# The hidden tensor between two convolution stages: stored and loaded by eight channels instead of four

## The chip, the cores and the metric

The kernel runs on the eight cores of one Trainium2 chip. Each core takes one of the eight images of the batch, with the same weights; no core reads what another wrote. The time is the device time in microseconds of the slowest core, and a figure for a kernel is the median over several executions.

## The reference, cut to what matters

```python
# x: (8, 64, 256, 256) float32; D = 64, C = 256, P = 8
x = conv(x, w_in, 1x1) + b_in                      # 64 -> 256 channels
xp = x cut into 8 x 8 patches
xp = irfft2(rfft2(xp) * fft_filter)                # one filter for each channel
x = conv(x, w_dw, 7x7, groups=C, 'SAME') + b_dw    # depthwise
x = gelu(x)                                        # exact form
x = conv(x, w_out, 1x1) + b_out                    # 256 -> 64 channels
```

Everything is float32. The circular filter within a patch and the 7x7 convolution after it are both linear, so for each channel they make one map from a patch of 8 x 8 pixels to 14 x 14 pixels (the "composite").

## The kernel before, in words

A core's image is worked as 16 strips of 16 rows. A block is 16 rows by 8 columns, 128 pixels, one pixel in each of the 128 partitions; a strip has 32 blocks (BX = 32). float32 operands are split in two parts (`hi` and `lo`) that TensorE multiplies with three matmuls in place of one.

**Stage 1, `conv_in_beside_composites` (L70 to L396).** For each strip `u`, TensorE makes h for all 256 channels, with pixels in the partitions (L238, L239). ScalarE and VectorE each put one half of the strip's blocks from PSUM into `hs[u % 2]` (`put_pair`, L304 to L314): strips with an even number go into `h_first`, those with an odd number into `h_last`, both [128 partitions, 256 channels, 32 blocks]. SyncE stores a finished strip to DRAM in eight pieces of 32 channels, spread over the sets of the next strip (`store`, L182 to L188); `put_pair` of strip u waits until all eight pieces of strip u - 2 are stored (L311). The last strip isn't stored: it stays in `h_last`. Between the sets, units of work make the composites of all channels (L253 to L276), which go to DRAM through `stage` (L216). SyncE also loads two strips of x ahead (`load`, L174).

**Layout of h in DRAM (L804).** `hidden` is [64 groups, 128 pixels, 15 strips, 4 channels, 32 blocks]. For one group, each partition's 15 strips are one run of 7680 bytes. A store of one piece writes, for each partition, eight runs of 4 x 32 floats = 512 bytes. A load of one group (`load_h`, L513) is one DMA of 128 x 7680 bytes, 960 KB.

**Stage 2, `composites_applied_then_conv_out`, the channels' loop (L554 to L684 and L704 to L782).** The loop runs over 256 channels, in 64 groups of `GRP` = 4. `h` is [128, 2 slots, 16 strips, 4 channels, 32 blocks]; for each group

- SyncE loads the 15 stored strips into a slot. `load_h(k)` waits until VectorE has made the `lo` of all channels of group k - 2 (L515).
- GpSimd copies the sixteenth strip of the group's channels from `h_last` into the same slot (`put_last`, L706 to L711, 128 columns), and then makes the small `elo_under` (L725).
- VectorE makes, for each channel, `hi` = h + bias (L768), `lo` (L776) and two copies by halves, `beside` and `low` (L777, L781). In channels 0 and 2 of a group it also makes `elo`, the low part of the next group's composites (L736). At a group's first channel it waits for the load and for GpSimd's copy (L759, L760).
- ScalarE makes the high part `ehi` of the composites two groups ahead (L659), the other two halves of `low` and `beside` two channels ahead (L651), and the gelu out of PSUM into `g` (L682), which has two slots of four channels; at a group's first channel it waits until the stores of the group before last have landed (L678, L679).
- TensorE does 18 matmuls a channel (L616), with three slots of `hi`, `lo`, `low`, `beside`, and four PSUM buffers.
- SyncE stores `g`: the 16 pixels 24 to 39 (`DIRECT`) go with one DMA a channel to the tile `direct` (L524), the other 24 and 88 rows to DRAM (L529).

The order on SyncE is written out (L554 to L570): for group k, first `load_h(k + 2)`, then `load_e(k + 4)` (three DMAs, 476 KB), then the stores of group k, each of which waits for its gelu. Ahead of the loop stand `load_h(0)`, the biases, `load_e(0)`, `load_h(1)`, `load_e(1)` to `load_e(3)` and the weights of the last convolution.

**Stage 3, the last convolution (L577 to L587, L621 to L642, L686 to L702, L784 to L795).** It takes `direct` and 60 loads of gelu from DRAM, writes y into a part of `h_last`, and stores it. The tile `direct` is [128, 2, 16 pixels, 16, 33]; its second half (channels 128 to 255) is first written by the store of channel 128.

Of the kernel before, what the change touches and what calls it, by code (L numbers as in the profile page):

```python
# [24 lines left out]
F32 = mybir.dt.float32  # L25
# [11 lines left out]
GRP = 4  # L37
BANK = 512
DMA = 16
# [30 lines left out]
def conv_in_beside_composites(nc, sems, x, w_in_t, filt_t, wdw_t, cos_c, tap_c, e_dram, h_dram, h_last):  # L70
# [10 lines left out]
    C = w_in_t.shape[1]  # L81
# [49 lines left out]
    with ExitStack() as ctx:  # L131
# [41 lines left out]
        def _(sp):  # L173
# [8 lines left out]
            def store(u, piece):  # L182
                for done in ev:
                    sp.wait_ge(done, (u + 1) * SETS // 2)
                c0, c1 = piece * C // PIECES, (piece + 1) * C // PIECES
                sp.dma_start(h_view[u, :, c0 // GRP:c1 // GRP, :],
                             hs[u % 2][:, c0:c1, :].rearrange("p (g j) b -> p g (j b)", j=GRP)
# [211 lines left out]
def composites_applied_then_conv_out(nc, sems, b_in_r, b_dw_r, e_dram, h_dram, h_last, w_out_t, b_out_c, g_dram, y):  # L399
# [9 lines left out]
    GROUPS, _, STORED, _, BX = h_dram.shape  # L409
    BY = STORED + 1  # L410
    C, D = w_out_t.shape
    W = y.shape[2]
# [29 lines left out]
    with ExitStack() as ctx:  # L442
# [4 lines left out]
        bias = o.sbuf("bias", [D, 1])  # L447
        direct = o.sbuf("direct", [128, KH, DIRECT, TY - 1, TX])
# [8 lines left out]
        h = n.sbuf("h", [128, 2, BY, GRP, BX])  # L457
# [6 lines left out]

        yb = h_last[0:2 * D].rearrange("p c b -> p (c b)")[:, 0:(TY - 1) * W].rearrange("p (t w) -> p t w", w=W)
        ps = o.psum("ps", [128, BUFS, 2 * BANK])
        b_loaded = n.sem("b_loaded")
        e_loaded = [n.sem(f"e_loaded{i}") for i in range(E_SLOTS)]
        h_loaded, h_put = [n.sem(f"h_loaded{i}") for i in range(2)], n.sem("h_put")
# [19 lines left out]
        block = ctx.enter_context(nc.Block())  # L489

# [9 lines left out]
        def _(sp):  # L500
# [12 lines left out]
            def load_h(k):  # L513

                wait(sp, h_lo, GRP * (k - 1))  # L515
                sp.dma_start(h[:, k % 2, 0:STORED].rearrange("p y j b -> p (y j b)"),
                             h_dram[k].rearrange("p y j b -> p (y j b)")).then_inc(h_loaded[k % 2], DMA)
# [36 lines left out]
            load_h(0)  # L554
# [10 lines left out]
            for k in range(GROUPS):  # L565
                if k + 2 < GROUPS:
                    load_h(k + 2)
                if k + E_SLOTS + 1 < GROUPS:
                    load_e(k + E_SLOTS + 1)
                store_g(k)  # L570
# [134 lines left out]
        def _(pool):  # L705
            def put_last(k):  # L706

                wait(pool, h_lo, GRP * (k - 1))

                wait(pool, e_under, 2 * (k - 1))  # L710
                nc.gpsimd.tensor_copy(h[:, k % 2, STORED], h_last[:, k * GRP:(k + 1) * GRP, :]).then_inc(h_put, 1)  # L711
# [4 lines left out]
            for k in range(GROUPS):  # L716
                if k + 1 < GROUPS:
                    put_last(k + 1)
                pool.wait_ge(h_put, min(k + 2, GROUPS))
# [10 lines left out]
        def _(dve):  # L730
# [24 lines left out]
            for c in range(C):  # L755
                k, j = divmod(c, GRP)
                if j == 0:

                    dve.wait_ge(h_loaded[k % 2], DMA * (k // 2 + 1))  # L759
                    dve.wait_ge(h_put, k + 1)  # L760
# [106 lines left out]
```

## Time and profile before

| | us |
|---|---|
| median of 3 executions | 1369.69 |
| lowest and highest | 1366.28, 1381.23 |
| profiled execution, time | 1363.37 |
| profiled execution, span of the slowest core (7) | 1361.6 |
| spans of all cores | 1343.5 to 1361.6 |

The profile is of one execution, on its slowest core. Its span is from the first to the last instruction of that core; the execution's own time is 1.8 us longer. All times in the rows are microseconds from the start of the span, unless marked ns. PE is TensorE's matmuls, PEld its weight loads, DVE is VectorE, ACT ScalarE, POOL GpSimd, SPq the queue of SyncE that issues the DMAs.

### The profile page before, as it was taken

The page shows a single profiled execution, that of the slowest core. Times are in us where ns is not written, and L with a number is a line of the kernel's source. Part 1 is how long each engine was busy: PE and PEld are TensorE (multiplying, and loading weights), DVE is VectorE, ACT ScalarE, POOL GpSimd, SP SyncE. Part 2 cuts the span into 40 slices and gives each one's busy share as a digit, 9 for nine tenths or more (in the row PEclk, how much of TensorE's full clock was granted, in tenths as well). Part 3 has the DMA queues.
Part 4 walks back from the last instruction along what each step waited for, and adds up shares of the span by engine and source line. Part 5 has one row for each costly group of instructions (what it writes and reads, how often), then busy time and mean ns, then how long its engine had stood idle before and what let it go on. Part 6 is the DMA issues. An engine that isn't in the chain of part 4 may idle for free.

```text
span 1361.6 us, 23444 instructions; the slowest of 8 cores (1343.5 to 1361.6 us)
## 1 busy us (share of the span) xinstructions
PE 1219.4 (90%) x8464; PEld 1089.8 (80%) x8464; DVE 1076.9 (79%) x1672; ACT 989.0 (73%) x1390; POOL 111.6 (8%) x197
## 2 busy tenths in 40 slices
PE   2999999999965999999989999989999978887776
PEld 2999999999965989898989999989999944433332
DVE  4657666676756989888989998988998969998887
ACT  2546555555635888878978887878888868887775
POOL 0000000000001111111112111111111100000000
PEclk9878887778876888788878887878887878998999
DMA  8499999899976988898989988889898679999994
GB/s 181 94 277 263 245 272 286 208 288 257 265 214 163 262 230 248 235 229 241 262 231 254 259 244 236 262 231 239 242 265 242 186 239 340 328 330 324 325 314 124
DMA packets 257240, 338.07 MB, mean 248 GB/s; under 512 B 14860, under 2 KB 199782, under 8 KB 250086
## 3 DMA queue, kind: packets, MB, share of 16 engines
q1 hardware_dynamic: 257126, 336.57, 88.6%
q8 instruction: 69, 1.13, 0.4%
q14 instruction: 45, 0.37, 0.1%
HBM read 174.77 MB, written 153.09 MB: 241 GB/s over the span
## 4 chain that ended last, share of the span: by engine, by line
DMA 29%; DVE 26%; PE 7%; issue 4%; ACT 3%; SPq 1%; ACTq 0%
DMA sp_h<-hidden 24%; DVE sp_lo L776 7%; DVE sp_hi L768 5%; DMA y<-h_last 5%; PE out_ps L616 4%; PE out_ps L631 3%; DVE sp_beside L777 3%; DVE sp_elo L736 3%; DVE h_last L795 3%; DVE out_graw L792 3%; DVE sp_low L781 3%; ACT out_ghi L699 2%; DMA sp_eraw<-composites 1%; DVE out_direct L792 1%; SPq L510 0%
## 5 line engine op out<-in xcount | busy, mean ns | idle before, releaser
L616 PE MATMUL out_ps<-sp_hi,sp_ehi 128*128 128x272 f32 (+1 forms) x1024 | 322.1, 315 | 48.9 <-DVE sp_low L781 48.9
L616 PE MATMUL out_ps<-sp_hi,sp_elo 128*128 128x272 f32 (+1 forms) x1024 | 316.9, 309 | 0.0
L616 PE MATMUL out_ps<-sp_lo,sp_ehi 128*128 128x272 f32 (+1 forms) x1024 | 316.6, 309 | 0.0
L616 PEld LDWEIGHTS out_ps<-sp_hi,sp_ehi 128*128 128x128 f32 x1024 | 224.7, 219 | 60.8 <-DVE sp_low L781 31.0
L651 ACT CAST sp_low<-sp_hi 64x512 fp32r<-64x512 f32 x256 | 164.5, 643 | 91.5 <-DVE sp_hi L768 85.8
L616 PE MATMUL out_ps<-sp_low,sp_ehi 128*48 128x238 f32 (+3 forms) x1024 | 227.6, 308 | 0.0
L616 PEld LDWEIGHTS out_ps<-sp_lo,sp_ehi 128*128 128x128 f32 x1024 | 227.1, 222 | 0.0
L616 PEld LDWEIGHTS out_ps<-sp_hi,sp_elo 128*128 128x128 f32 x1024 | 224.4, 219 | 0.0
L631 PE MATMUL out_ps<-out_ghi,out_w_parts 128*64 128x512 f32 x512 | 173.5, 422 | 50.6 <-DVE out_graw L792 41.6
L776 DVE SCALAR_TENSOR_TENSOR sp_lo<-sp_h,sp_b_in,sp_hi 128x512 fp32r<-128x512 f32 x256 | 192.2, 751 | 4.6
L682 ACT ACTIVATE sp_g<-out_ps,sp_b_dw 128x561 f32<-128x561 f32 x256 | 186.1, 727 | 8.9 <-PE out_ps L616 5.1
L768 DVE TENSOR_SCALAR sp_hi<-sp_h,sp_b_in 128x512 fp32r<-128x512 f32 x256 | 130.0, 508 | 68.0 <-DMA sp_h<-hidden 55.1
L238 PE MATMUL in_psx<-in_w_hi,in_xsplit 128*128 128x256 f32 x512 | 155.8, 330 | 22.5 <-DVE in_xsplit L354 15.5
L631 PEld LDWEIGHTS out_ps<-out_ghi,out_w_parts 128*64 128x64 f32 x512 | 65.2, 143 | 131.1 <-DVE out_graw L792 84.2
L651 ACT CAST sp_beside<-sp_hi 64x512 fp32r<-64x512 f32 x256 | 163.4, 638 | 0.0
L616 PE MATMUL out_ps<-sp_beside,sp_elo_under 128*48 128x238 f32 (+1 forms) x512 | 159.6, 312 | 0.0
L792 DVE TENSOR_TENSOR out_graw<-out_graw,out_ghi 128x1024 fp32r<-128x1024 f32 x112 | 136.3, 1227 | 23.6 <-ACT out_ghi L699 22.2
L239 PE MATMUL in_psx<-in_w_lo,in_xsplit 128*128 128x256 f32 x512 | 145.9, 310 | 0.0
L616 PEld LDWEIGHTS out_ps<-sp_low,sp_ehi 128*48 128x48 f32 x1024 | 139.0, 137 | 0.2
L238 PEld LDWEIGHTS in_psx<-in_w_hi,in_xsplit 128*128 128x128 f32 x512 | 115.5, 226 | 25.0 <-issue 17.9
L702 ACT ACTIVATE h_last<-out_ps,out_bias 64x512 f32<-64x512 f32 x64 | 82.3, 1286 | 51.4 <-PE out_ps L631 38.3
L239 PEld LDWEIGHTS in_psx<-in_w_lo,in_xsplit 128*128 128x128 f32 x512 | 116.1, 227 | 0.0
(68 smaller groups left out, 2037.3 us busy)
## 6 DMA issues: line engine op xcount, KB each, us to landing
sp_h<-hidden SPq DMA_DIRECT2D x64, 960.0 KB, 11.6
out_graw<-gelu SPq DMA_DIRECT2D x54, 1056.0 KB, 14.0
gelu<-sp_g SPq DMA_DIRECT2D x64, 726.0 KB
hidden<-in_h_first SPq DMA_DIRECT2D x64, 512.0 KB, 5.0
hidden<-h_last SPq DMA_DIRECT2D x56, 512.0 KB, 6.7
sp_eraw<-composites SPq DMA_DIRECT2D x128, 196.0 KB, 7.1
in_xs<-x SPq DMA_DIRECT2D x32, 512.0 KB, 8.5
y<-h_last SPq DMA_DIRECT2D x16, 1024.0 KB, 12.9
```

What stands on the lines that cost most here:

```text
L238: pe.matmul(out, lhs, real(whi[:, :]), start=True, stop=False)
L239: mm = pe.matmul(out, lhs, real(wlo[:, :]), start=False, stop=True)
L616: mm = pe.matmul(bank[0:reached, r0 + dy - t0:r1 + dy - t0, 0:cols], real(e.rearrange("p y x -> p (y x)")), real(v[:, c % V_SLOTS, r0:r1, ...
L631: mm = pe.matmul(y_ps[0:D, q % NB].rearrange("p (t c) -> p t c", c=BX), real(w_parts[:, f, a]), real(v[:, f]), start=i == 0, stop=i == len ...
L651: done = act.copy(real(t[64:128, c % V_SLOTS, :, PAD:PAD + BX]), src)
L682: act.activation(g[:, k % 2, j], ps[:, c % BUFS, AT:AT + TY * TROW].rearrange("p (t c) -> p t c", c=TROW)[:, :, 0:TX], ACT.Gelu, bias=b_dw ...
L702: act.activation(dst, src, ACT.Identity, bias=bias[:, 0:1]).then_inc(y_out[0], 1)
L736: dve.tensor_tensor(real(elo[:, k % E_SLOTS, :, dx, :, 0:cols]), comp, ehi[:, k % E_SLOTS, :, dx, 0:BLK_Y, 0:cols], ALU.subtract).then_inc ...
L768: dve.tensor_scalar(real(big), src, in_bias, None, ALU.add).then_inc(h_hi, 1)
L776: dve.scalar_tensor_tensor(real(rest), src, in_bias, big, ALU.add, ALU.subtract).then_inc(h_lo, 1)
L777: dve.tensor_copy(real(beside[0:64, slot, :, 2 * PAD:2 * PAD + BX]), hi[64:128, slot, :, inside]).then_inc(lower_dve, 1)
L792: dve.tensor_tensor(real(window(q)), window(q), ghi[:, q % HI_SLOTS], ALU.subtract).then_inc(g_lo, 1)
```

## The change

h goes to DRAM and comes back by groups of eight channels (`HGRP` = 8). `hidden` is [32, 128, 15, 8, 32]: a store of a piece writes four runs of 1024 bytes for each partition, and a load is one DMA of 128 x 15,360 bytes, 1920 KB. All else keeps its groups of four.

A slot of h is now as large as the two before it. In the loop's first half (channels 0 to 127) there are three slots: `h_own`, and two that lie on the second half of `direct`, which is not written until channel 128. In the second half there are two: `in_last`, which is the part of `h_last` that holds channels 0 to 127 of the last strip, and `h_own`. The load of the sixteenth group of eight (channels 128 to 135) into `in_last` waits for GpSimd's copies of groups 0 to 15. Group 0 is loaded with two DMAs of four channels each, with semaphores of their own. SyncE issues a load of h at every second group of four: two groups of eight ahead in the first half, one ahead in the second. GpSimd copies the last strip by 256 columns at every second group.

```diff
+HGRP = 8
-                sp.dma_start(h_view[u, :, c0 // GRP:c1 // GRP, :],
-                             hs[u % 2][:, c0:c1, :].rearrange("p (g j) b -> p g (j b)", j=GRP)
+                sp.dma_start(h_view[u, :, c0 // HGRP:c1 // HGRP, :],
+                             hs[u % 2][:, c0:c1, :].rearrange("p (g j) b -> p g (j b)", j=HGRP)
                              ).then_inc(h_stored[u % 2], DMA)
...
+    HALF = H_GROUPS // 2
+    H_SLOTS = 3
...
+        lent = Stage(nc, sems, mem, "lent")
+        lent.sbuf("kept", [128, DIRECT, TY - 1, TX])
+        h_lent = lent.sbuf("h", [128, 2, BY, HGRP, BX])
+        mem.close()
         direct = o.sbuf("direct", [128, KH, DIRECT, TY - 1, TX])
...
-        h = n.sbuf("h", [128, 2, BY, GRP, BX])
+        h_own = n.sbuf("h", [128, BY, HGRP, BX])
...
+        h_slots = [(h_own[:], h_lent[:, 0], h_lent[:, 1])[k % H_SLOTS] for k in range(HALF)]
+        h_slots += [(in_last, h_own[:])[k % 2] for k in range(HALF, H_GROUPS)]
...
+        def free_from(k):
+            return HGRP * (k - H_SLOTS + 1 if k < HALF else k - 1)
...
             def load_h(k):
-                wait(sp, h_lo, GRP * (k - 1))
-                sp.dma_start(h[:, k % 2, 0:STORED].rearrange("p y j b -> p (y j b)"),
-                             h_dram[k].rearrange("p y j b -> p (y j b)")).then_inc(h_loaded[k % 2], DMA)
+                if k == HALF:
+                    sp.wait_ge(h_put, HALF)
+                else:
+                    wait(sp, h_lo, free_from(k))
+                sp.dma_start(h_slots[k][:, 0:STORED].rearrange("p y j b -> p (y j b)"),
+                             h_dram[k].rearrange("p y j b -> p (y j b)")).then_inc(h_loaded[k % H_SLOTS], DMA)
...
-            load_h(0)
+            for j in range(0, HGRP, GRP):
+                sp.dma_start(h_slots[0][:, 0:STORED, j:j + GRP].rearrange("p y j b -> p y (j b)"),
+                             h_dram[0][:, :, j:j + GRP].rearrange("p y j b -> p y (j b)")
+                             ).then_inc(h_loaded[0] if j else h_early, DMA)
...
             for k in range(GROUPS):
-                if k + 2 < GROUPS:
-                    load_h(k + 2)
+                kh, odd = divmod(k, HGRP // GRP)
+                if not odd:
+                    if kh + 2 <= HALF:
+                        load_h(kh + 2)
+                    elif HALF < kh + 1 < H_GROUPS:
+                        load_h(kh + 1)
...
             def put_last(k):
-                wait(pool, h_lo, GRP * (k - 1))
-                wait(pool, e_under, 2 * (k - 1))
-                nc.gpsimd.tensor_copy(h[:, k % 2, STORED], h_last[:, k * GRP:(k + 1) * GRP, :]).then_inc(h_put, 1)
+                wait(pool, h_lo, free_from(k))
+                wait(pool, e_under, 2 * (k - 1) * (HGRP // GRP))
+                nc.gpsimd.tensor_copy(h_slots[k][:, STORED], h_last[:, k * HGRP:(k + 1) * HGRP, :]).then_inc(h_put, 1)
...
-                if k + 1 < GROUPS:
-                    put_last(k + 1)
-                pool.wait_ge(h_put, min(k + 2, GROUPS))
+                if k % (HGRP // GRP) == 0 and k // (HGRP // GRP) + 1 < H_GROUPS:
+                    put_last(k // (HGRP // GRP) + 1)
+                    pool.wait_ge(h_put, k // (HGRP // GRP) + 2)
...
-                if j == 0:
-                    dve.wait_ge(h_loaded[k % 2], DMA * (k // 2 + 1))
-                    dve.wait_ge(h_put, k + 1)
-                src = h[:, k % 2, :, j, :]
+                kh, jh = divmod(c, HGRP)
+                if c == 0:
+                    dve.wait_ge(h_early, DMA)
+                    dve.wait_ge(h_put, 1)
+                elif c == GRP:
+                    dve.wait_ge(h_loaded[0], DMA)
+                elif jh == 0:
+                    dve.wait_ge(h_loaded[kh % H_SLOTS], DMA * (kh // H_SLOTS + 1))
+                    dve.wait_ge(h_put, kh + 1)
+                src = h_slots[kh][:, :, jh, :]
...
-    h_dram = nc.dram_tensor("hidden", [C // GRP, 128, BY - 1, GRP, BX], F32).ap()
+    h_dram = nc.dram_tensor("hidden", [C // HGRP, 128, BY - 1, HGRP, BX], F32).ap()
```

## Rows read from the trace of the kernel before

**Rows 1.** The page: busy us, share, instructions; the last chain by line.
```profile
PE 1219.4 (90%) x8464; PEld 1089.8 (80%) x8464; DVE 1076.9 (79%) x1672; ACT 989.0 (73%) x1390; POOL 111.6 (8%) x197
...
DMA sp_h<-hidden 24%; DVE sp_lo L776 7%; DVE sp_hi L768 5%; DMA y<-h_last 5%; PE out_ps L616 4%; PE out_ps L631 3%; DVE sp_beside L777 3%; DVE sp_elo L736 3%; DVE h_last L795 3%; DVE out_graw L792 3%; DVE sp_low L781 3%; ACT out_ghi L699 2%; DMA sp_eraw<-composites 1%; DVE out_direct L792 1%; SPq L510 0%
```
**Rows 2.** Span and clock: the slowest core, the other die.
```profile
core 7: 1361.6 us, clock 0.825
die 0 (median of its cores): 1349.3 us, clock 0.961
```
**Rows 3.** Stretches: us; PE, PEld, DVE, ACT, POOL busy; clock, DMA, GB/s.
```profile
130.00:230.00 100.00, 96.19 (x821) 95.10 (x821) 68.94 (x83) 58.73 (x82) 0.00 (x0) 0.80 1.04 268
...
540.00:640.00 100.00, 93.63 (x665) 90.48 (x664) 84.55 (x167) 81.97 (x129) 15.23 (x27) 0.80 0.87 235
...
940.00:1040.00 100.00, 98.92 (x719) 96.73 (x718) 90.62 (x175) 86.72 (x137) 17.63 (x30) 0.81 0.90 246
...
424.00:440.00 16.00, 15.74 (x105) 15.53 (x106) 15.36 (x31) 14.09 (x21) 1.82 (x4) 0.74 0.46 108
```
**Rows 4.** Waits on core 7: us in total, times, longest.
```profile
DVE sp_hi L768 <- DMA sp_h<-hidden: 55.1, 44, 4.0
...
ACT in_h_first L313 <- DMA hidden<-in_h_first: 25.3, 7, 5.2
DVE in_h_first L313 <- DMA hidden<-in_h_first: 23.9, 7, 5.1
...
PEld in_psx L238 <- ACT in_h_first L313: 7.1, 6, 2.7
...
PE in_psx L238 <- DVE in_h_first L313: 6.4, 6, 2.5
...
ACT sp_g L682 <- DMA gelu<-sp_g: 0.3, 1, 0.3
```
**Rows 5.** VectorE in order of time: start, us, what, idle before.
```profile
430.99 0.55 DVE L768 TENSOR_SCALAR sp_hi<-sp_h,sp_b_in 128x512 fp32r<-128x512 f32 x1
...
967.45 0.61 DVE L768 TENSOR_SCALAR sp_hi<-sp_h,sp_b_in 128x512 fp32r<-128x512 f32 x1
...
977.47 0.49 DVE L768 TENSOR_SCALAR sp_hi<-sp_h,sp_b_in 128x512 fp32r<-128x512 f32 x1 [0.22 <-DMA sp_h<-hidden]
...
1086.21 0.49 DVE L768 TENSOR_SCALAR sp_hi<-sp_h,sp_b_in 128x512 fp32r<-128x512 f32 x1 [0.34 <-PE out_ps L616]
```
**Rows 6.** The loads of h, L516.
```profile
DMA to landing us min/median/max: 5.8/11.6/15.4
```
**Rows 7.** DMA packets, MB, share: from 130, from 1110, from 400 us.
```profile
q1 hardware_dynamic: 95204, 52.23, 100.7%
...
DMA packets 23263, 73.52 MB, mean 320 GB/s; under 512 B 1200, under 2 KB 15536, under 8 KB 16560
...
q1 hardware_dynamic: 23252, 73.38, 96.8%
...
sp_h<-hidden SPq DMA_DIRECT2D x1, 960.0 KB, 6.8
```
**Rows 8.** The loop's start in order of time, ScalarE.
```profile
421.19 1.35 ACT L659 CAST sp_ehi<-sp_eraw 128x704 fp32r<-128x704 f32 x2 [3.04 <-DMA sp_eraw<-composites]
```
**Rows 9.** SyncE's DMA issues around one group.
```profile
966.55 0.34 SPq L516 DMA_DIRECT2D sp_h<-hidden  x1
968.57 2.33 SPq L510 DMA_DIRECT2D sp_eraw<-composites  x3
...
973.58 1.06 SPq L529 DMA_DIRECT2D gelu<-sp_g  x2
...
976.39 0.34 SPq L516 DMA_DIRECT2D sp_h<-hidden  x1
```
**Rows 10.** The page's DMA issues: KB each, median us to landing.
```profile
sp_eraw<-composites SPq DMA_DIRECT2D x128, 196.0 KB, 7.1
...
sp_eraw<-composites SPq DMA_DIRECT2D x64, 84.0 KB, 10.2
```

More of the change, by code:

```diff
@@ L399, in composites_applied_then_conv_out @@
 def composites_applied_then_conv_out(nc, sems, b_in_r, b_dw_r, e_dram, h_dram, h_last, w_out_t, b_out_c, g_dram, y):
-    GROUPS, _, STORED, _, BX = h_dram.shape
+    H_GROUPS, _, STORED, _, BX = h_dram.shape
     BY = STORED + 1
     C, D = w_out_t.shape
+    GROUPS = C // GRP
+    HALF = H_GROUPS // 2
+    H_SLOTS = 3
     W = y.shape[2]
@@ L447, in composites_applied_then_conv_out @@
         bias = o.sbuf("bias", [D, 1])
+        mem = ExitStack()
+        lent = Stage(nc, sems, mem, "lent")
+        lent.sbuf("kept", [128, DIRECT, TY - 1, TX])
+        h_lent = lent.sbuf("h", [128, 2, BY, HGRP, BX])
+        mem.close()
         direct = o.sbuf("direct", [128, KH, DIRECT, TY - 1, TX])
@@ L465, in composites_applied_then_conv_out @@
         yb = h_last[0:2 * D].rearrange("p c b -> p (c b)")[:, 0:(TY - 1) * W].rearrange("p (t w) -> p t w", w=W)
+        in_last = h_last[:, 0:C // 2, :].rearrange("p c b -> p (c b)").rearrange("p (y j b) -> p y j b",
+                                                                               j=HGRP, b=BX)
+        h_slots = [(h_own[:], h_lent[:, 0], h_lent[:, 1])[k % H_SLOTS] for k in range(HALF)]
+        h_slots += [(in_last, h_own[:])[k % 2] for k in range(HALF, H_GROUPS)]
         ps = o.psum("ps", [128, BUFS, 2 * BANK])
@@ L468, in composites_applied_then_conv_out @@
         e_loaded = [n.sem(f"e_loaded{i}") for i in range(E_SLOTS)]
-        h_loaded, h_put = [n.sem(f"h_loaded{i}") for i in range(2)], n.sem("h_put")
+        h_loaded = [n.sem(f"h_loaded{i}") for i in range(H_SLOTS)]
+        h_early, h_put = n.sem("h_early"), n.sem("h_put")
         raw_zero, zero = n.sem("eraw_zero"), n.sem("zero")
```

## The prediction

> **What bounds the kernel now.** I read, in this order: the page's busy rows and its chain, the cores' spans and clocks, who waited for whom on the slowest core, the busy time by stretches, the order in time of VectorE and of the DMA-issuing queue around one group, and the DMA rows.
>
> The page shows three compute engines at 90, 79 and 73 per cent of the span, and a chain that ended last with 24% on the load of h and the rest spread over VectorE [rows 1]. So no single engine is the bound; a loop of engines and transfers is. Core 7 ends last at 1361.6 us, with a granted clock of 0.825, while cores 0 to 3 sit near 0.96 and end about 12 us earlier [rows 2]. A clock 14% lower costs under 1%: TensorE is not the bound alone.
>
> There are three stages: the first convolution to about 402 us, the channels' loop from 424 to 1094 us, the last convolution after it. In the first, core 7's TensorE is 96.19% busy and the DMA share is 1.04 [rows 3]; at seven of the strip changes ScalarE and VectorE wait for the stores of h_first, 25.3 and 23.9 us in all, and TensorE waits behind them for 7.1 + 6.4 = 13.5 us [rows 4]. In the loop VectorE waits 44 times for a load of h, 55.1 us [rows 4]. The last stage has nothing of this change.
>
> How long is one group of four channels? From the hi of channel 4 at 430.99 to that of channel 255 at 1086.21 are 655.2 us for 62.75 groups: 10.44 us [rows 5]. Without a wait VectorE takes 9.80 us (977.47 - 967.45 - 0.22, [rows 5]). TensorE issues 72 matmuls a group; the best stretch of 100 us has 719, so 10.01 us a group, with TensorE busy 98.92% at a clock of 0.81; another has 665, so 10.83 us [rows 3]. The floor of core 7 is therefore 9.9 us (98.92% of 10.01) and at most 0.54 us of 10.44, 35 us over 64 groups, can be won in the loop, not the 55.1 that the wait says: where VectorE does not wait for h, TensorE is soon full.
>
> Why does it wait? A load of h is issued when VectorE has finished the group that had its buffer, and is needed one group (9.8 us) later; it lands after 11.6 us in the median [rows 6].
>
> **The change part by part.**
>
> *Stores of h in packets of 1 KB (stage 1).* The 120 stores have 1024 packets of 512 bytes each, after it 512 of 1 KB: 61,440 packets fewer. What is a packet worth? Between 130 and 330 us, 95,204 packets and 52.23 MB took 100.7% of 16 engines, 33.9 ns each at 549 bytes; in the last stage, 1110 to 1340 us, 23,252 packets and 73.38 MB took 96.8%, 153 ns each at 3156 bytes [rows 7]. A line through both gives 8.8 ns a packet and 0.0458 ns a byte: 32.2 ns for 512 bytes, 55.7 ns for 1 KB. A store falls from 2.06 to 1.78 us of all engines, the eight of a strip by 2.2 us, the stage by 34 us of DMA time. That is mostly hidden: it pays only where ScalarE and VectorE wait at a strip's change, 3.6 us each time (25.3 / 7), and the last store of the strip then finds a queue shorter by up to 2.2 us. I take half of TensorE's 13.5 us: -7 us (bounds 0 and -13.5, since more than its waits it can't gain). If the full DMA queue was no cause, it is nothing.
>
> The Trainium skill ("DMA: Bandwidth & Descriptors", Specifications) gives 512 bytes as the smallest transfer for full line rate. By it packets of 512 bytes and 1 KB cost the same per byte and the -7 would be 0, the forecast 1360.
>
> *The loop's start.* Two loads for group 0, and load 1 of twice the size, now stand ahead of the composites of groups 0 and 1, which ScalarE needs first: it starts the second pair at 421.19, after 3.04 us of waiting for the load [rows 8], and VectorE waits for that pair. That is 1.97 MB more in front. At the last stage's 320 GB/s it is 6.1 us, at the loop's 246 GB/s 8.0 us [rows 3, 7]; I take +6, as little else is in the queue. None of it can be a gain, for nothing there moves forward. Load 2 follows at once, into time in which the DMA share is 0.46 [rows 3].
>
> *First half of the channels, three buffers.* Load k+2 is issued 16 channels less 7.2 us ahead of its use (7.2 us worked out below), some 32 us. That is above the longest landing in the loop, 15.4 us, by more than a second megabyte can cost; VectorE waits no more. What is late next: TensorE at 9.9 us a group, and the DMA engines, whose share was 0.90 in the best stretch. I take 20.2 us for eight channels in place of 20.88: 16 x -0.68 = -11 us (bounds 0, if the DMA engines are the limit, and 16 x -1.08 = -17).
>
> *Second half, two buffers, 15 loads (17 to 31) that can be waited for.* The issue no longer waits for VectorE but stands behind the stores of the group before: VectorE starts a group at 967.45, the gelu stores are issued from 973.58 to 974.64, 7.2 us after it [rows 5, 9]. The load is needed eight channels after that start, 19.6 us: 12.4 us to land in. It holds 1.97 MB. From below: the first load of h, alone, landed after 6.8 us; 0.98 MB more at 320 GB/s makes 9.8 us [rows 7]. Then nothing is waited for, -1.08 x 15 = -16 us. From above: 11.6 us, plus 1.75 us because it is issued right behind the gelu stores instead of at 976.39, plus 3.1 to 4.0 us for the second megabyte: 16.4 to 17.4 us, a period of 23.6 to 24.6 us in place of 20.88, +41 to +56 us. Which? In the upper sum the gelu stores ahead find the same queue as now, in which the last load of the composites, issued some 3.4 us behind h's, takes another 10.2 us [rows 9, 10]; so the gelu stores, issued 7.0 to 8.1 us behind h's, find the queue 5 to 6 us long. In the changed order a group without a load of h stands ahead of them, and up to 4.0 us of that queue are gone. So 17.35 - 4.0 = 13.35 us, a period of 20.55 us: -0.33 x 15 = -5 us.
>
> *Load of the sixteenth group into h_last* waits for the copies of the last strip up to group 15, which GpSimd has made by channel 104, ahead of SyncE, which is at 112: nothing. GpSimd's copies are half as many and twice as long and wait eight channels back; GpSimd is 8% busy [rows 1]: nothing. The gelu buffer has two slots: where a 1.97 MB load stands ahead of a group's stores, ScalarE could wait up to 1 us for them every second group. Now it does so for 0.3 us in all [rows 4]; TensorE's four result banks cover it. Without that cover it would be 16 us.
>
> Sum: -7 + 6 - 11 - 5 = -17 us on the profiled execution's 1363.37 us (span 1361.6): 1346.4. That execution is 6.3 us under the median 1369.69, so the forecast is 1352.7, written 1353.
>
> **The rivals.**
>
> *A, the load is too late in the second half (slower).* Place: VectorE's first hi of each group of eight, 17 to 31. For it: the issue has moved behind the gelu stores, and 11.6 us already was too long. Against it: the halved number of loads. Price: +41 to +56 in place of -5, the rest stays at -12: +29 to +44, so about 1406. It decides from a landing of 14.5 us on, where (L + 7.2 - 20.88) x 15 eats the 12 us; past 15.4 us the kernel is over 1% slower.
>
> *B, some DMA engines are full (no change).* The loads of the composites show it: of three issued within 2 us the first two land after 7.1 us, the third, the smallest, after 10.2 us [rows 10], and the share stays near 0.9 in the loop whether a group takes 10.01 or 10.83 us. If a part of the engines works without a pause, more buffers only move the wait: both loop terms are 0, the sum is -1, the time 1369. Against it: in stage 1 the share reached 1.04, and the best stretch ran at 10.01 us.
>
> By the Trainium skill ("DMA: Bandwidth & Descriptors", Why a DMA increments its semaphore by 16 and not by 1) a DMA from SyncE runs on the largest number of engines, at most 16, that divides the outermost sizes, so the gelu stores of 88 and 24 rows on 11 and 12 of them; these would carry 183 KB a group where the mean is 159, and 0.89 of mean share would be 1.02 for them. The composites' landings agree with such an imbalance.
>
> *C, the engines become the bound (faster by more).* Both halves at TensorE's 9.9 us a group, 31 x -1.08 = -33; stage 1 the whole -13.5; start +6: -41, 1329. For it: 719 matmuls in the best stretch. Against it: the DMA share of 0.90 there.
>
> **How the numbers follow.** Forecast 0.50, its own range 1340 to 1366; A 0.17; B 0.20; C 0.13. A measurement of this kernel tells about 1%, 13.7 us, from no change: faster means below 1356. Of the forecast 0.30 of 0.50 lie there, with C 0.43; the rest of the forecast and B make 0.39; A and a sliver 0.18. The range leaves out the far half of C and of A: 1328 to 1396.
>
> **What would show it.** Right: no wait of VectorE for h before channel 136, waits of at most 1 us afterwards, loads of h in the second half landing after 13 to 14 us, the waits for h_first's stores in stage 1 near 12 us, ScalarE's second pair of composites starting near 427 us, packets fewer by some 61,000. Wrong: landings of 15 us or more and waits of 3 us from channel 136 on (A); a period that stays at 20.8 us in the first half, with ScalarE waiting for gelu stores or composites in h's place (B); TensorE over 98% busy throughout the loop (C); a stage 1 as long as before although its packets are fewer.

## The result, and the profile after

The changed kernel takes 1399.22 us in the median (1391.46 to 1412.7), the kernel before 1367.99 us beside it. The ratio is 1.0221, with a 95% interval of 1.0135 to 1.0306: slower, though the interval leaves open whether by as much as 2%. The forecast had 1353 and "faster", and the time is outside its range of 1328 to 1396. The ratio compares the executions counted as fast alone (1391.46, 1392.66, 1393.17 and 1405.79 against 1360.99, 1366.28 and 1369.69), and without 1405.79, in which one die ran at a clock of 0.84, it would be 1.020. The profiled execution took 1392.66 us, 29.3 more than the one before.

The page, first the busy rows, then the packets, the last chain by line and the DMA issues:

```profile
PE 1168.6 (84%) x8464; PEld 1030.9 (74%) x8464; DVE 1080.1 (78%) x1672; ACT 988.5 (71%) x1390; POOL 98.2 (7%) x165
...
DMA packets 194918, 338.05 MB, mean 243 GB/s; under 512 B 14364, under 2 KB 141686, under 8 KB 183798
...
DMA sp_h<-hidden 10%; DMA h_last<-hidden 8%; PE out_ps L646 8%; DVE sp_lo L810 6%; DVE sp_hi L802 5%; PE out_ps L661 4%; DMA y<-h_last 4%; DVE sp_beside L811 3%; DVE h_last L829 3%; DVE out_graw L826 3%; DVE sp_low L815 3%; DVE sp_elo L765 3%; ACT out_ghi L729 2%; SPq L552 1%; DMA sp_eraw<-composites 1%
...
sp_h<-hidden SPq DMA_DIRECT2D x13, 1920.0 KB, 16.6
lent_h<-hidden SPq DMA_DIRECT2D x10, 1920.0 KB, 16.7
```

TensorE is 84% busy in place of 90%, and 18% of the chain is still a load of h: 10% into the kernel's own buffer and 8% into `h_last`. `lent_h` is not in the chain. Only loads for the loop's second half go into `h_last`, so the time is to be looked for there.

The waits (engine, line waited for: us in total, times, longest), core 5, the slowest:

```profile
DVE sp_hi L802 <- DMA sp_h<-hidden: 39.3, 8, 7.7
...
ACT in_h_first L314 <- DMA hidden<-in_h_first: 26.1, 7, 6.5
ACT sp_g L712 <- DMA gelu<-sp_g: 25.8, 12, 4.7
DVE in_h_first L314 <- DMA hidden<-in_h_first: 24.6, 7, 6.4
DVE sp_hi L802 <- DMA h_last<-hidden: 23.4, 7, 4.2
```

8 + 7 waits for h are the 15 loads of the second half, every one of them, 62.7 us and 4.2 us each; before there were 44 of 1.25 us [rows 4]. The waits for the stores of h_first look as they were, from core 7 before to core 5 after (25.3 and 26.1 us). ScalarE's waits for the gelu stores are new: 0.3 before; 25.4 of the 25.8 us lie between 424 and 746 us, in the first half.

VectorE in order of time, the first `hi` of channels 4, 128 (745.91), three groups of eight, and channel 255:

```profile
426.56 0.49 DVE L802 TENSOR_SCALAR sp_hi<-sp_h,sp_b_in 128x512 fp32r<-128x512 f32 x1
...
745.91 0.61 DVE L802 TENSOR_SCALAR sp_hi<-h_last,sp_b_in 128x512 fp32r<-128x512 f32 x1
...
936.13 0.49 DVE L802 TENSOR_SCALAR sp_hi<-h_last,sp_b_in 128x512 fp32r<-128x512 f32 x1 [3.77 <-DMA h_last<-hidden]
...
960.38 0.49 DVE L802 TENSOR_SCALAR sp_hi<-sp_h,sp_b_in 128x512 fp32r<-128x512 f32 x1 [5.24 <-DMA sp_h<-hidden]
...
983.18 0.49 DVE L802 TENSOR_SCALAR sp_hi<-h_last,sp_b_in 128x512 fp32r<-128x512 f32 x1 [3.20 <-DMA h_last<-hidden]
...
1112.49 0.49 DVE L802 TENSOR_SCALAR sp_hi<-sp_h,sp_b_in 128x512 fp32r<-128x512 f32 x1
```

From them, on core 5: first half (745.91 - 426.56) / 124 x 8 = 20.60 us for eight channels, second half (1112.49 - 745.91) / 127 x 8 = 23.09. The same two divisions as means over the eight cores, which are used for all kernels below: before 20.92 and 20.86, after 20.38 and 22.93.

More means over the cores place the rest. The loop's first `hi` is no mark of the end of stage 1, since VectorE waits before it for the biases. First the last copy of stage 1 on VectorE and the first `hi` before (core 7), then the same two after (core 5), with SyncE's issues between them:

```profile
398.26 0.69 DVE L313 COPY h_last<-in_psx 128x512 f32<-128x512 f32 x1 [0.66 <-PE in_psx L239]
...
413.27 0.49 DVE L768 TENSOR_SCALAR sp_hi<-sp_h,sp_b_in 128x512 fp32r<-128x512 f32 x1 [5.52 <-DMA sp_b_dw<-b_dw_r]
```
```profile
380.66 0.69 DVE L314 COPY h_last<-in_psx 128x512 f32<-128x512 f32 x1 [0.52 <-PE in_psx L240]
...
387.14 1.66 SPq L578 DMA_DIRECT2D sp_h<-hidden  x2
388.85 7.42 SPq L582 DMA_DIRECT2D sp_b_in<-b_in_r  x1
...
404.62 0.49 DVE L802 TENSOR_SCALAR sp_hi<-sp_h,sp_b_in 128x512 fp32r<-128x512 f32 x1 [13.06 <-DMA sp_b_dw<-b_dw_r]
```

| mean over eight cores, us | before | after | difference |
|---|---|---|---|
| end of TensorE's last matmul of stage 1 | 386.7 | 378.1 | -8.6 |
| from there to the first `hi` | 15.2 | 19.9 | +4.8 |
| first `hi` | 401.8 | 398.0 | -3.8 |
| from it to channel 4 | 18.2 | 21.7 | +3.4 |
| channel 255 | 1075.4 | 1099.5 | +24.1 |

So: -8.6 in stage 1, +8.2 at the loop's start, -8.4 in the first half, +32.9 in the second, +24.1 in all. The mean of the eight spans grew by 25.3 us, the slowest core's by 29.3.

SyncE's DMA issues around the three groups of eight shown above, which begin at 936.13, 960.38 and 983.18 (start, us, line, target<-source):

```profile
941.93 1.62 SPq L552 DMA_DIRECT2D gelu<-sp_g  x2
943.60 0.90 SPq L539 DMA_DIRECT2D sp_h<-hidden  x1
944.59 5.40 SPq L530 DMA_DIRECT2D sp_eraw<-composites  x3
...
952.78 1.31 SPq L552 DMA_DIRECT2D gelu<-sp_g  x2
956.23 1.97 SPq L530 DMA_DIRECT2D sp_eraw<-composites  x3
...
966.44 0.79 SPq L552 DMA_DIRECT2D gelu<-sp_g  x2
967.27 0.90 SPq L539 DMA_DIRECT2D h_last<-hidden  x1
968.27 5.78 SPq L530 DMA_DIRECT2D sp_eraw<-composites  x3
```

The group begins at 936.13, its load for the next is issued at 943.60, 7.5 us later and right behind two gelu stores, and VectorE goes on at 960.38: landed after 16.8 us. The next one: 960.38, 967.27 (6.9 us later), 983.18, landed after 15.9.

The busy time by stretches, core 5 (us; PE, PEld, DVE, ACT, POOL; clock, DMA share, GB/s):

```profile
540.00:640.00 100.00, 93.55 (x692) 90.65 (x691) 89.92 (x173) 85.58 (x136) 16.17 (x25) 0.97 0.87 249
940.00:1040.00 100.00, 89.03 (x640) 84.88 (x639) 81.59 (x161) 79.00 (x126) 11.70 (x20) 0.95 0.79 223
```

The DMA view of the second half, core 5 (KB each, median us to landing):

```profile
h_last<-hidden SPq DMA_DIRECT2D x7, 1920.0 KB, 15.9
sp_h<-hidden SPq DMA_DIRECT2D x7, 1920.0 KB, 16.8
```

Against [rows 3], 692 matmuls stand for 665 in the first half and 640 for 719 in the second; 665 and 719 are the emptiest and the fullest stretch of the loop before. Over 440 to 740 us together it is 2097 for 2056, over 740 to 1040 us 1876 for 2099. The DMA share has fallen to 0.79 there: the engines as a whole have time to spare while VectorE waits for them. TensorE's granted clock is 0.94 to 0.95 on all eight cores, higher than core 7's 0.825 before [rows 2], so it is no cause.

### The profile page after: what moved, and what is told of

Read it like the earlier page. It is cut to its first block, busy times and chain, and to the rows that moved or that the text cites. A ratio compares the mean times of both kernels' runs of the same rounds, so it can differ in the third digit from the quotient of the medians.

```text
span 1390.9 us, 23284 instructions; the slowest of 8 cores (1361.4 to 1390.9 us)
## 1 busy us (share of the span) xinstructions
PE 1168.6 (84%) x8464; PEld 1030.9 (74%) x8464; DVE 1080.1 (78%) x1672; ACT 988.5 (71%) x1390; POOL 98.2 (7%) x165
## 4 chain that ended last, share of the span: by engine, by line
DVE 27%; DMA 22%; PE 11%; issue 4%; ACT 4%; SPq 3%; ACTq 0%; DVEq 0%
DMA sp_h<-hidden 10%; DMA h_last<-hidden 8%; PE out_ps L646 8%; DVE sp_lo L810 6%; DVE sp_hi L802 5%; PE out_ps L661 4%; DMA y<-h_last 4%; DVE sp_beside L811 3%; DVE h_last L829 3%; DVE out_graw L826 3%; DVE sp_low L815 3%; DVE sp_elo L765 3%; ACT out_ghi L729 2%; SPq L552 1%; DMA sp_eraw<-composites 1%
## 5 line engine op out<-in xcount | busy, mean ns | idle before, releaser
L646 PE MATMUL out_ps<-sp_hi,sp_ehi 128*128 128x272 f32 (+1 forms) x1024 | 313.4, 306 | 104.0 <-DVE sp_low L815 92.7
L646 PEld LDWEIGHTS out_ps<-sp_hi,sp_ehi 128*128 128x128 f32 x1024 | 204.1, 199 | 120.4 <-DVE sp_low L815 60.1
L712 ACT ACTIVATE sp_g<-out_ps,sp_b_dw 128x561 f32<-128x561 f32 x256 | 186.0, 727 | 37.0 <-DMA gelu<-sp_g 25.8
L646 PEld LDWEIGHTS out_ps<-sp_hi,sp_elo 128*128 128x128 f32 x1024 | 204.4, 200 | 0.0
L646 PEld LDWEIGHTS out_ps<-sp_lo,sp_ehi 128*128 128x128 f32 x1024 | 203.7, 199 | 0.0
L239 PE MATMUL in_psx<-in_w_hi,in_xsplit 128*128 128x256 f32 x512 | 142.9, 308 | 35.2 <-DVE in_xsplit L355 16.5
L240 PE MATMUL in_psx<-in_w_lo,in_xsplit 128*128 128x256 f32 x512 | 134.0, 291 | 0.0
L239 PEld LDWEIGHTS in_psx<-in_w_hi,in_xsplit 128*128 128x128 f32 x512 | 101.7, 199 | 39.2 <-issue 23.5
L689 ACT CAST sp_ehi<-sp_eraw 128x704 fp32r<-128x704 f32 (+1 forms) x128 | 93.5, 732 | 35.8 <-DMA sp_eraw<-composites 32.6
L811 DVE CAST sp_beside<-sp_hi 64x512 fp32r<-64x512 f32 x256 | 111.6, 436 | 8.0
L815 DVE CAST sp_low<-sp_lo 64x512 fp32r<-64x512 f32 x256 | 114.8, 448 | 0.0
## 6 DMA issues: line engine op xcount, KB each, us to landing
out_graw<-gelu SPq DMA_DIRECT2D x54, 1056.0 KB, 14.2
```

The costliest lines, as they stand in the source:

```text
L239: pe.matmul(out, lhs, real(whi[:, :]), start=True, stop=False)
L240: mm = pe.matmul(out, lhs, real(wlo[:, :]), start=False, stop=True)
L646: mm = pe.matmul(bank[0:reached, r0 + dy - t0:r1 + dy - t0, 0:cols], real(e.rearrange("p y x -> p (y x)")), real(v[:, c % V_SLOTS, r0:r1, ...
L689: act.copy(real(ehi[:, k % E_SLOTS, :, d, 0:ROWS_R, 0:comp.shape[3]]), comp).then_inc(e_hi, 1)
L712: act.activation(g[:, k % 2, j], ps[:, c % BUFS, AT:AT + TY * TROW].rearrange("p (t c) -> p t c", c=TROW)[:, :, 0:TX], ACT.Gelu, bias=b_dw ...
L811: dve.tensor_copy(real(beside[0:64, slot, :, 2 * PAD:2 * PAD + BX]), hi[64:128, slot, :, inside]).then_inc(lower_dve, 1)
```

## The experiments

Ratios are against the kernel before on the same chip, with 95% intervals; periods are the means over eight cores for eight channels, first / second half.

**e1_fours.** The kernel before, with the same lent memory used for slots of four channels: six in the first half, four in the second.

```diff
-        h = n.sbuf("h", [128, 2, BY, GRP, BX])
+        h_own = n.sbuf("h", [128, 2, BY, GRP, BX])
...
+        first = [h_own[:, 0], h_own[:, 1]] + [h_lent[:, i] for i in range(4)]
+        second = [in_last[:, 0], in_last[:, 1], h_own[:, 0], h_own[:, 1]]
...
-                if k + 2 < GROUPS:
-                    load_h(k + 2)
+                while due < GROUPS and due <= (min(k + 5, 3 + 2 * k) if due < HALF else k + 3):
+                    load_h(due)
+                    due += 1
```

> The lent memory without the groups of eight: loads and stores stay at four channels, and the same memory is cut into six slots in the first half and four in the second. Theory 1 (a slot of eight channels is free too late: the load of the second half can only be issued 7 us into the group before, has 12.4 us and takes 16.4): here a load is issued three groups of four ahead, some 22 us before its use, so VectorE waits for h nowhere, eight channels take 20.2 to 20.6 us in both halves, and the ratio to before is 0.985 to 0.997. Theory 2 (the DMA engines are the bound of the loop, and any deeper order of the queue only moves the wait): eight channels stay at 20.8 us in both halves, ScalarE waits for gelu stores or composites, ratio 0.997 to 1.005.

Measured: 1322.46 us, ratio 0.9694 (0.9606 to 0.9782), 19.93 / 19.46, VectorE with no wait for h on any core; theory 1 had the waits right and the gain too small. Its loads in the second half, core 0:

```profile
h_last<-hidden SPq DMA_DIRECT2D x14, 960.0 KB, 14.0
sp_h<-hidden SPq DMA_DIRECT2D x13, 960.0 KB, 14.4
```

They land later than before's 11.6 us [rows 6], and it costs nothing: a load issued at 943.81 is for the group that begins at 966.21, 22.4 us on. Memory lent in pieces of four channels keeps three groups of four in reserve where the changed kernel keeps one of eight, and 20.8 us for eight channels is no bound of the DMA engines.

**e2_load_first.** The changed kernel; in the second half the load is issued ahead of the gelu stores of the odd group.

```diff
             def store_g(k):
...
+                nxt = (k + 1) // 2 + 1
+                if k % 2 == 1 and HALF < nxt < H_GROUPS:
+                    load_h(nxt)
...
-                    elif HALF < kh + 1 < H_GROUPS:
-                        load_h(kh + 1)
```

> The changed kernel, but in the second half the load of h is issued ahead of the gelu stores of the odd group, not behind them. Theory 1 (the load waits in the queue for the 0.95 MB of gelu stores): it is issued 1.5 us earlier and lands after 12 to 13 us, VectorE's waits for h of 62.7 us fall below 20, eight channels of the second half take 20.6 to 21.5 us in place of 22.9, and the stores come later, so ScalarE waits for them some more; ratio to before about 1.00 to 1.01. Theory 3 (1.97 MB take 16 us wherever they stand): the landing stays at 16, only the 1.5 us are won, eight channels take 21.5 to 22 us, ratio 1.010 to 1.017.

Measured: 1362.25 us, ratio 0.9975 (0.9931 to 1.002), 20.26 / 21.09. The DMA view of the second half, core 3, and a row of the waits:

```profile
h_last<-hidden SPq DMA_DIRECT2D x7, 1920.0 KB, 9.9
sp_h<-hidden SPq DMA_DIRECT2D x7, 1920.0 KB, 9.8
```
```profile
ACT sp_g L713 <- DMA gelu<-sp_g: 65.2, 27, 4.1
```

The same bytes land after 9.9 us instead of 15.9 to 16.8 (9.4 instead of 16.1 as means of the cores' medians): the two gelu stores issued ahead of the load had cost it 6 to 7 us, more than the 3 to 4 that were expected. VectorE no longer waits for h. A part comes back: the stores now stand behind 1.97 MB, ScalarE waits 65.2 us for them, and the second half stays at 21.09.

**e3_split_before, e4_split_after.** Before and after, with the gelu store of 88 rows cut into 80 and 8.

```diff
-    G_DMAS = 2
+    G_DMAS = 3
...
-                for px, t0 in ((slice(0, late), 1), (slice(FIRST_PX + DIRECT, PX), 0)):
+                for px, t0 in ((slice(0, late), 1), (slice(FIRST_PX + DIRECT, PX - 8), 0), (slice(PX - 8, PX), 0)):
```

> The kernel before, with the gelu store of 88 rows cut into one of 80 rows and one of 8. Theory 2 (a part of the DMA engines is full, because a store of 88 rows runs on 11 of them): the fuller engines have 0.9 us less to do in each group of four; the load of h lands after about 10.7 us in place of 11.6, eight channels take 20.0 to 20.4 us in place of 20.85, ratio 0.980 to 0.992. If the stores are spread evenly anyway: the landings stay, and one more DMA issue of 0.5 us a group changes nothing or costs up to 0.2%; ratio 0.998 to 1.002.

> The changed kernel with the same cut of the gelu store. Theory 2 (unevenly filled engines stand in front of the load): the load of 1920 KB lands after about 15.4 us in place of 16.4, eight channels of the second half take 22.0 us in place of 22.9, the first half 20.0 in place of 20.4; ratio to before 1.003 to 1.013. Otherwise as the changed kernel: 1.022.

Measured: before 1350.53 us, ratio 0.9908 (0.9868 to 0.9947), 20.64 / 20.65; after 1369.34 us, ratio 0.9997 (0.9949 to 1.0046), 19.77 / 21.59. In the kernel before the cut does less than was expected: a load lands after 11.4 us in the mean of the cores and not after 10.7, and the period is 20.65 and not 20.0 to 20.4. In the changed kernel it does more: 1.003 to 1.013 and a second half of 22.0 were expected. There the second half's loads land some 2 us earlier (core 0):

```profile
h_last<-hidden SPq DMA_DIRECT2D x7, 1920.0 KB, 14.9
sp_h<-hidden SPq DMA_DIRECT2D x7, 1920.0 KB, 14.0
```

So the shape of the gelu store (rival B) has a price: the cut is worth 0.9% before and some 2.2% after. It is a part of the loss, and not the reason that the kernel before runs at 20.9, for the cut leaves it at 20.65 where e1, uncut, runs at 19.46 to 19.93. By the Trainium skill ("DMA: Bandwidth & Descriptors", Why a DMA increments its semaphore by 16 and not by 1) a store of 88 rows runs on 11 engines and one of 80 on 16. The two ratios agree with that rule; which engines a store used stands in no row, so that the uneven spread is what the cut mends is argued and not shown.

**e5_no_loads, e8_half_bytes.** The changed kernel, with loads 18 to 31 left out and VectorE's waits for them too, and with loads 17 to 31 of 7 strips in place of 15. Both work on old contents of the slots, and their results are not those of the reference.

```diff
-                    elif HALF < kh + 1 < H_GROUPS:
+                    elif kh + 1 == HALF + 1:
...
-                    dve.wait_ge(h_loaded[kh % H_SLOTS], DMA * (kh // H_SLOTS + 1))
+                    if kh <= HALF + 1:
+                        dve.wait_ge(h_loaded[kh % H_SLOTS], DMA * (kh // H_SLOTS + 1))
```
```diff
-                sp.dma_start(h_slots[k][:, 0:STORED].rearrange("p y j b -> p (y j b)"),
-                             h_dram[k].rearrange("p y j b -> p (y j b)")).then_inc(h_loaded[k % H_SLOTS], DMA)
+                rows = STORED if k <= HALF else STORED // 2
+                sp.dma_start(h_slots[k][:, 0:rows].rearrange("p y j b -> p (y j b)"),
+                             h_dram[k][:, 0:rows].rearrange("p y j b -> p (y j b)")).then_inc(h_loaded[k % H_SLOTS], DMA)
```

> The changed kernel without the loads of h for groups of eight 18 to 31 (the old contents of the slots are used: part of the computation is left out). It shows what the second half takes when nothing of h is moved or waited for. Theory 1 (the loads are waited for, the engines could do eight channels in 19.4 to 19.8 us): 19.4 to 19.8 us in place of 22.9, so some 48 us less than the changed kernel. If anything else than the load had slowed the second half (GpSimd's copies, reading h out of h_last), it stays above 20.5 us.

> The changed kernel, but the loads of h for groups of eight 17 to 31 bring only 7 of the 15 strips, 896 KB in place of 1920 (part of the computation works on old contents). Theory 1 (the landing is the queue ahead plus the load's own bytes at 3.3 to 4 us a megabyte): it lands after 12.4 to 13.2 us in place of 16.4, and eight channels of the second half take 19.6 to 20.4 us in place of 22.9. If the landing is set by what stands ahead alone, it stays at 15 to 16 us and the period above 22.

Measured, one execution each: 1334.44 us and 1342.12 us, the kernel before 1362.29; 20.22 / 19.84 and 20.19 / 20.20. Without loads the second half has a floor of 19.84, and GpSimd's copies and the reading out of `h_last`, which are still there, are no cause of the loss. With somewhat under half the bytes, behind the same gelu stores (760 to 1060 us, core 7):

```profile
h_last<-hidden SPq DMA_DIRECT2D x7, 896.0 KB, 13.4
sp_h<-hidden SPq DMA_DIRECT2D x7, 896.0 KB, 12.9
```

As means of the cores' medians 13.1 us, and 16.1 with the whole load: the second megabyte costs some 3.0 us, at the low end of the forecast's 3.1 to 4.0. And 13.1 is close to what the forecast had for a load of 960 KB at that place, 11.6 + 1.75.

**e6_stores_1k.** The kernel before with stage 1's stores in runs of 1 KB as in the changed kernel, and nothing else of it; a load of four channels then reads runs of 512 bytes.

```diff
...
-                sp.dma_start(h[:, k % 2, 0:STORED].rearrange("p y j b -> p (y j b)"),
-                             h_dram[k].rearrange("p y j b -> p (y j b)")).then_inc(h_loaded[k % 2], DMA)
+                j0 = k % 2 * GRP
+                sp.dma_start(h[:, k % 2, 0:STORED].rearrange("p y j b -> p y (j b)"),
+                             h_dram[k // 2][:, :, j0:j0 + GRP].rearrange("p y j b -> p y (j b)")
+                             ).then_inc(h_loaded[k % 2], DMA)
```

> The kernel before, only with h stored in runs of 1 KB; the loads stay at four channels and two slots, and read runs of 512 bytes. Stage 1: the prediction had -7 us from the packets; the profile of the changed kernel shows the same waits for the stores of h_first (26 us) and, core by core, the same end of the stage, so I now expect 0 to -2 us there. The loop: a load has 1920 packets of 512 bytes, 0.3 to 1 us slower, and each is waited for, so eight channels take 21.0 to 22.0 us in place of 20.85; ratio 1.003 to 1.025.

Measured: 1499.46 us, ratio 1.1027 (1.0998 to 1.1056), 25.39 / 25.56. The forecast of its loop, 21.0 to 22.0, missed by far. From 740 to 1200 us of core 6, the packets and the loads, then the waits, then SyncE's issues:

```profile
q1 hardware_dynamic: 98785, 90.47, 82.6%
...
sp_h<-hidden SPq DMA_DIRECT2D x35, 960.0 KB, 14.2
```
```profile
DVE sp_hi L772 <- DMA sp_h<-hidden: 212.5, 52, 9.6
```
```profile
802.27 0.90 SPq L519 DMA_DIRECT2D sp_h<-hidden  x1
803.27 9.64 SPq L512 DMA_DIRECT2D sp_eraw<-composites  x3
812.96 2.49 SPq L528 DMA_DIRECT2D out_direct<-sp_g  x4
815.49 0.96 SPq L533 DMA_DIRECT2D gelu<-sp_g  x2
816.50 0.91 SPq L519 DMA_DIRECT2D sp_h<-hidden  x1
```

A load's landing grew from 11.6 to 14.2 us, and three issues of composites behind it took 9.64 us of SyncE instead of 2.33 [rows 9]. Everything that SyncE issues next is later by that, the gelu stores and the next load too: 14.2 us from one load to the next in these rows, 12.7 in the mean of the loop. That SyncE's round, not the landing alone, sets this length is read from these rows and was not tried apart.

What the run does show for the change is stage 1, apart from the two loads ahead of the biases: its last matmul ends at 377.2 us in the mean of the cores (386.7 before, 378.1 in the changed kernel), and the first `hi` follows at 394.0 (401.8 and 398.0). It was expected to come 0 to 2 us earlier.

**e7_fours_split.** e1 with the cut of e3.

> Six and four slots of four channels, and the gelu store of 88 rows cut into 80 and 8. In the version without the cut ScalarE waits 24 us for gelu stores and eight channels take 19.9 us in the first half, 19.45 in the second. Theory 2 (the stores run on a part of the engines, which are then the fullest): both halves at 19.4 to 19.5, ScalarE's waits for the stores under 8 us, ratio to before 0.960 to 0.967. Otherwise as without the cut: 0.969.

Measured: 1322.23 us, ratio 0.9751 (0.9634 to 0.9867), 19.92 / 19.50: not to be told from e1, and theory 2's 19.4 to 19.5 in both halves and its ratio missed. ScalarE's waits for gelu stores fell from 18.8 to 12.8 us in the mean of the cores (23.9 to 7.5 from slowest to slowest) and nothing came of it. TensorE is full (core 2):

```profile
740.00:840.00 100.00, 99.98 (x740) 93.42 (x739) 96.62 (x186) 91.72 (x145) 17.87 (x30) 1.00 0.98 264
840.00:940.00 100.00, 99.25 (x739) 93.41 (x739) 96.73 (x185) 91.56 (x144) 17.00 (x30) 1.00 0.99 263
```

740 matmuls in 100 us are 9.73 us a group of four, 19.46 for eight channels: the least that this order of work takes in these runs. The DMA share of 0.98 here is not the bound, for e1 ran 742 and 743 matmuls in the same stretches of its core 0 at a share of 0.91.

**e9_three.** The kernel before with one more slot of four channels (three), each load still issued two groups ahead.

```diff
+        first = [h_own[:, 0], h_own[:, 1], h_lent[:, 0]]
+        second = [h_own[:, 0], h_own[:, 1], in_last[:, 0]]
...
+        def free_from(k):
+            return GRP * (k - 2)
...
-                wait(sp, h_lo, GRP * (k - 1))
...
+                wait(sp, h_lo, free_from(k))
```

> The kernel before with three slots for h of four channels throughout (two of its own and one lent), each load 960 KB, still with 512-byte store packets, and issued two groups ahead at a moment when one free slot is left: two groups (some 20 us) lie between a slot's release and its need in both halves, and the load stands behind the gelu stores of the group, as in the changed kernel's second half. Theory 1 (the changed kernel lost because a whole 1920 KB load must land inside what is left of one group of eight): a load of half the size lands some 13 to 14 us after its issue, at the latest 1 us before its need, no wait of VectorE for h above 5 us in all; eight channels take 20.0 to 20.6 us, ratio 0.98 to 0.995. Theory 2 (any load that is issued behind gelu stores with only one slot in reserve comes late): waits of VectorE for h of over 40 us and a ratio of 1.00 to 1.02.

Measured: 1361.09 us, ratio 0.9995 (0.9955 to 1.0036), 20.82 / 20.72. The landing is theory 1's (13.1 us), the waits and the ratio are theory 2's (45.8 us in 32 waits on the slowest core, 39.9 in the mean; 1.00). One cycle, core 7, SyncE and VectorE:

```profile
890.31 1.06 SPq L545 DMA_DIRECT2D gelu<-sp_g  x2
891.41 0.91 SPq L532 DMA_DIRECT2D h_last<-hidden  x1
```
```profile
906.43 0.49 DVE L786 TENSOR_SCALAR sp_hi<-h_last,sp_b_in 128x512 fp32r<-128x512 f32 x1 [1.65 <-DMA h_last<-hidden]
```

The load is due 906.43 - 1.65 - 891.41 = 13.4 us after its issue and lands after 15.0. The issue no longer waits for VectorE, but it stands behind the gelu stores in SyncE's order, at most 1.7 us earlier than before. A slot more bought nothing, because the order of issues was left as it was. So it is not the size of a load alone that decides: half of it at the same place is late too, by less.

**e10_first_split.** e2 and e4 together.

> The changed kernel with both cures together: the second half's load is issued ahead of the gelu stores of the odd group, and the gelu store of 88 rows is cut into 80 and 8. Theory 1 (the load was late behind gelu stores that a part of the engines carried; moved ahead of them it makes them late, and cutting makes them short again): landing of the second half's loads 9 to 11 us, VectorE waits for h under 5 us, ScalarE's waits for gelu stores under 35 us (65 with the first cure alone), second half 20.2 to 20.8 us per eight channels, ratio 0.97 to 0.99. Theory 2 (what is late is the DMA engines' sum, whatever the order and the cut): second half at 21.0 us or above and a ratio of 0.992 to 1.00.

Measured: 1341.83 us, ratio 0.9845 (0.979 to 0.9901), 19.78 / 20.33; landings of 9.3 and 10.2 us, VectorE 0.4 us of wait for h. ScalarE still waits 56.2 us for gelu stores, so that number of theory 1 missed (under 35); its others held, and theory 2 falls. It is the best found with slots of eight channels, and 1.5% behind e1.

## Why the prediction was wrong

*What bounds the kernel.* It was read rightly that the load of h sets the pace, a transfer due 10 us after its issue that takes 11.6. The floor of 9.9 us a group, taken from core 7 at a clock of 0.81, was a little too high: at a clock of 1.00, e7 has 9.73.

*Stage 1, -7.* Right in size, though not by the wait that it named. Packets fell by 62,000 as forecast. The last matmul of stage 1 ends 8.6 us earlier in the two profiled executions. Over all the kernels here, each a mean of eight cores, it ends at 382.8 to 386.7 us with stores of 512 bytes (before, e1, e3, e7, e9) and at 376.1 to 378.9 with 1 KB (the changed kernel, e2, e4, e5, e6, e8, e10): 384.4 against 377.8, 6.6 us less (6.1 with the kernel before left out). But ScalarE's waits for h_first's stores did not go to 12 us: as means of the same kernels they are 31.3 and 27.0. Its waits for the stores of the composites fell too, from 6.1 to 3.8 us; what makes up the rest was not tried apart.

*The loop's start, +6.* Right in kind and too low: +4.8 us before the first `hi` and +3.4 from it to channel 4, 8.2 in all, where the bounds were 6.1 and 8.0. The forecast had the added megabytes stand ahead of the composites; the biases stand behind them as well, and VectorE waits for these first. They land 14.0 us after SyncE's first load of h, and 8.9 before (means of eight cores). A part of it is SyncE's own time: the issue of the first bias takes 5.6 us in place of 0.4 behind two loads that read runs of 512 bytes. The start has eaten the whole gain of stage 1.

*First half, -11.* Right in mechanism: no wait for h in it, and TensorE or the gelu stores late next. It came to -8.4, with 20.38 us in place of the 20.2 expected; ScalarE's new waits for gelu stores, which were put at nothing, are 25.4 us in this half on core 5. With the cut of e4 the half takes 19.77.

*Second half, -5.* The step that failed. The upper sum, 11.6 + 1.75 + 3.1 to 4.0 = 16.4 to 17.4, was worked out, and then 4.0 us were taken off it: "In the changed order a group without a load of h stands ahead of them, and up to 4.0 us of that queue are gone. So 17.35 - 4.0 = 13.35 us". The runs show both parts of the upper sum (e8: 13.1 us for the first megabyte, some 3.0 for the second) and nothing of the reduction: the landing was 16.1 us in the mean of the cores, 16.2 on core 5. The 4.0 us had no measured case behind them: the length of the queue was worked out from the landings of the composites [rows 9, 10] (5.5 to 6.6 us by that sum, not 5 to 6), but that a group without a load makes it shorter for a load issued behind the next group's stores was assumed. What a load issued there meets is not what older loads left behind, but the two gelu stores issued 0.8 to 1.7 us ahead of it, which are the same in either order; moved ahead of them it lands after 9.4 us in the mean and 9.9 on core 3 (e2), near the 9.8 that the lower sum gave. The period followed nearly as the forecast had it, landing plus 7.2: 16.2 + 7.2 = 23.4 where 23.09 was measured on core 5, and 16.1 + 7.2 = 23.3 where the mean is 22.93. 15.9 groups of 2.07 us are the 32.9 us.

*Rival A* is what happened: its place (the first `hi` of each group of eight from channel 136 on), a landing past its point of decision, 14.5 us, and its sign. Its 1406 was too much by 7, since landing and period came out just below the low end of its sums. *Rival B* holds in part (e3, e4); by its own working the fuller engines would carry 181 of 156 KB a group and not 183 of 159, on which nothing hangs. *Rival C*'s pace needs another use of the memory (e1, e7).

Shown by the runs: that the load's place behind the gelu stores makes it late (e2), how much of it is bytes (e8), and that the shape of the store of 88 rows has a share (e4). e10 reaches channel 255 11.9 us later than e1, in the means: 13.8 us are the second half and 3.1 the way to channel 4, less 2.3 in the first half and 2.6 before the first `hi`. That the 13.8 are ScalarE's wait for stores behind a load of 1.97 MB is likely (31.3 us in the second half in the mean of the cores, 4.3 in e1) and was not tried apart.

## What to carry to other kernels

Lent memory is best spent on more, smaller slots: the same bytes as slots of four channels gave 0.969, as slots of eight 1.022, because the slot in use can't be refilled and its size is taken off the lead. What the longer runs of the stores give (6.6 us of stage 1 here) is small beside that, and the larger first loads that come with them took it back here. Compare a load's landing with its lead, both counted from where the issue really stands in its queue; a further slot without an earlier issue gave 0.9995. And when a load moves behind stores, count those stores in full: they were 6 to 7 of its 16 us.

## What the runs showed of the hardware

How long SyncE is busy with an issue depends on what it has issued just before. The three issues of composites of one group, from the start of the first to the end of the third, are given as medians over eight cores from 760 to 1000 us. In the kernel before, where the load ahead of them had waited for VectorE and its own issue took 0.34 us [rows 9], they take 2.0 us. Where a load comes right behind the gelu stores, its own issue takes 0.9 us and the three behind it 4.3 us (e9, 960 KB), 5.1 (e8, 896 KB), 5.4 (the changed kernel, 1920 KB) and 7.9 (e6, 960 KB in runs of 512 bytes). But in e5, with no load of h there, they take 5.2 us right behind the gelu stores, and 1.9 where SyncE had waited in between; and in e2, where the load stands ahead of the gelu stores, 2.1 us right behind those. So the size of the load adds little, its short runs add more, and what makes up the rest was not tried apart.

Runs of 512 bytes are not free for loads. In e6 the queue's packets took 82.6% of 16 engines for 460 us and 90.47 MB, 67 us of engine time per MB; the kernel before had 58 us from 740 to 1060 us (30,059 packets, 78.11 MB, 88.9%). That is 15% more, and the loop took 22% more, the rest perhaps by SyncE's longer issues. For stores, runs of 1 KB in place of 512 bytes shortened stage 1 by 6.6 of 384.4 us. The Trainium skill ("DMA: Bandwidth & Descriptors", Specifications) puts the smallest transfer for line rate at 512 bytes. The trace differs on both sides, and the measurement decides.
